# A three-layer decoder block: the routing step's counts, gate products and final sum are placed anew

### Which function is being tuned?

```python
x = x + attn(layernorm(x))            # gated convolution with an MLP
x = x + xattn(layernorm(x), ctx)      # 8 heads, 64 keys, softmax
h = layernorm(x).reshape(4096, 512)   # routed layer, 8 experts, capacity 512
probs = softmax(h @ Wg)
mask = one_hot(argmax(probs), 8)
gate = sum(probs * mask, axis=1)
locations = cumsum(mask, axis=0) - 1.0
mask = mask * (locations < 512)
out = gate * any(mask) * (h @ We + be)   # one We and be for all experts
x = x + out
```

### Which lines change?

The last part of a block (counting matmuls, gate, final sum, store) runs in the step after the routing products, `Y_AT = 8`, so the drain has one step more. `oh` has two buffers. The update of `seen` is done on GpSimd, after the final sum. `gf` and `gk` are `tensor_scalar` with `rden` as a per-row scalar. The orders inside a step are other ones on all engines.

```diff
-        oh, seen = cb_("oh", [P, E], BF16), cb_("seen", [P, E], BF16)
+        oh, seen = cb_("oh", [P, 2, E], BF16), cb_("seen", [P, E], BF16)
-        LN2_AT, T2_AT, S_AT, PV_AT, WE_AT = 2, 3, 4, 6, 7
-        STEPS_TAIL = WE_AT
+        LN2_AT, T2_AT, S_AT, PV_AT, WE_AT, Y_AT = 2, 3, 4, 6, 7, 8
+        STEPS_TAIL = Y_AT
 # SyncE: store of the finished block first, then the load into the same slot
+                y = j(Y_AT)
+                if real(y):
+                    sp.wait_ge(yb_done, y + 1)
+                    sp.dma_start(out_v[(b - 1) * BSUBS + k], xr[:, k, :]).then_inc(out_stored[k], 16)
                 if not isinstance(b, int):
                     sp.wait_ge(out_stored[k], 16 * b)
...
 # TensorE: T3 transposes go from before the scores product to after it
+                if real(w):
+                    pe.wait_ge(xn3_done, w + 1)
+                    at_least(pe, t3_lo, w)
+                    transpose4(T3_B, xn3[:, (k - WE_AT) % 2, :], t3_tr)
+                if real(y):
+                    pe.wait_ge(oh_done, y + 1)
+                    pe.wait_ge(seen_done, y + 1)
+                    pe.matmul(LOC_B[:, 0:E], tri[:, :], oh[:, (k - Y_AT) % 2, :], start=True, stop=False)
+                    pe.matmul(LOC_B[:, 0:E], ones_b[:, :], seen[:, :], start=False, stop=True)\
+                      .then_inc(loc_done, 1)
...
                     product3(pe, WE_B[:, :], pairs(x3, we_w, KD)).then_inc(we_done, 1)
-                    pe.wait_ge(oh_done, w + 1)
-                    at_least(pe, kept_done, w)
-                    pe.wait_ge(seen_done, w + 1)
-
-                    pe.matmul(LOC_B[:, 0:E], tri[:, :], oh[:, :], start=True, stop=False)
-                    pe.matmul(LOC_B[:, 0:E], ones_b[:, :], seen[:, :], start=False, stop=True)\
-                      .then_inc(loc_done, 1)
 # ScalarE: the exponential of the router (e8) now runs before normalise(p), the last of a step
...
 # GpSimd, order in a step: bias, factors(l), subtract(s), then
+                if real(l):
...
+                    r = xr[:, (k - LN2_AT) % RING, :]
+                    pool.tensor_tensor(r, r, bo_row[:, :], ALU.add).then_inc(bo_done, 1)
+                if real(y):
+                    pool.wait_ge(gk_done, y + 1)
+                    pool.wait_ge(seen_done, y + 1)
+                    pool.tensor_tensor(gbe[:, :], be_row[:, :], gf[:, :].to_broadcast([P, D]), ALU.mult)\
+                        .then_inc(gbe_done, 1)
+                    pool.wait_ge(gbe_done, y + 1)
+                    pool.wait_ge(y_done, y + 1)
+                    r = xr[:, k, :]
+                    pool.tensor_tensor(r, r, gbe[:, :], ALU.add).then_inc(yb_done, 1)
+                    pool.wait_ge(loc_done, y + 1)
+                    pool.tensor_tensor(seen[:, :], seen[:, :], oh[:, (k - Y_AT) % 2, :], ALU.add).then_inc(seen_done, 1)
                 if real(p):
                     factors(p, k % 2, va3, nm3, rs3, nb3, va3_done, nm3_done, rs3_done, xn3_done, nb3_done)
 # and last the product ex times rw; before, factors(p) came right after the subtract
...
 # VectorE, order in a step: prT, stats(l), x2T, scores and maximum, x3T, then
+                if real(y):
+                    dve.wait_ge(den_done, y + 1)
+                    dve.reciprocal(rden[:, :], den[:, :]).then_inc(rden_done, 1)
+                    dve.wait_ge(loc_done, y + 1)
+
+                    dve.scalar_tensor_tensor(kv[:, :], LOC_B[:, 0:E], float(CAP), oh[:, (k - Y_AT) % 2, :],
+                                             ALU.is_le, ALU.mult, accum_out=kept[:, :]).then_inc(kept_done, 1)
...
+                    dve.tensor_scalar(gf[:, :], kept[:, :], rden[:, :], None, ALU.mult)
+                    dve.tensor_scalar(gk[:, :], kept[:, :], rden[:, :], S_SCALE, ALU.mult, ALU.mult)\
+                       .then_inc(gk_done, 1)
+                    dve.wait_ge(we_done, y + 1)
+                    dve.wait_ge(gk_done, y + 1)
+                    r = xr[:, k, :]
+                    dve.scalar_tensor_tensor(r, WE_B[:, :], gk[:, :], r, ALU.mult, ALU.add).then_inc(y_done, 1)
 # then x2 and stats(p), the routing row (lm to oh), and su, ri, rw
...
-                    dve.tensor_tensor(seen[:, :], seen[:, :], oh[:, :], ALU.add).then_inc(seen_done, 1)
...
-                    dve.tensor_tensor(gf[:, :], kept[:, :], rden[:, :], ALU.mult)
-                    dve.scalar_tensor_tensor(gk[:, :], kept[:, :], S_SCALE, rden[:, :], ALU.mult, ALU.mult)\
-                       .then_inc(gk_done, 1)
```

More of the change, by code:

```diff
@@ L1129, in bass_decoder_kernel @@
                                                                  sem("eqp_done"), sem("pm_done"), sem("oh_done"))
-        seen_done, den_done, rden_done, kept_done = (sem("seen_done"), sem("den_done"), sem("rden_done"),
-                                                     sem("kept_done"))
+        den_done, rden_done, kept_done, seen_done = sem("den_done"), sem("rden_done"), sem("kept_done"), sem("seen_done")
         gk_done, y_done, gbe_done, yb_done = sem("gk_done"), sem("y_done"), sem("gbe_done"), sem("yb_done")
-        LN2_AT, T2_AT, S_AT, PV_AT, WE_AT = 2, 3, 4, 6, 7
-        STEPS_TAIL = WE_AT
+        LN2_AT, T2_AT, S_AT, PV_AT, WE_AT, Y_AT = 2, 3, 4, 6, 7, 8
+        STEPS_TAIL = Y_AT
         def real(j):
@@ L1176, in step @@
                       .then_inc(x1_landed[k], 16)
[L1177 to L1182, removed]
             steps(sp, step, lambda sp: sp.wait_ge(x1_stored, 16 * TILES))
@@ L1202, in step @@
             def step(b, k, j):
-                p, t, s, w = j(PV_AT), j(T2_AT), j(S_AT), j(WE_AT)
+                p, t, s, w, y = j(PV_AT), j(T2_AT), j(S_AT), j(WE_AT), j(Y_AT)
                 if real(p):
@@ L1213, in step @@
                     transpose4(T2_B, xn2[:, (k - T2_AT) % 2, :], t2_tr)
[L1214 to L1217, removed]
                 if real(s):
@@ L1295, in step @@
                        .then_inc(ex_done, 1)
-                if real(p):
-                    normalise(p, k % 2, xr[:, (k - PV_AT) % RING, :], xn3, rs3, nb3, nb3_done, t3_tr, xn3_done)
                 if real(w):
@@ L1304, in step @@
                                    accum_out=den[:, :]).then_inc(den_done, 1)
+                if real(p):
+                    normalise(p, k % 2, xr[:, (k - PV_AT) % RING, :], xn3, rs3, nb3, nb3_done, t3_tr, xn3_done)
                 if isinstance(b, int) and s == 2:
@@ L1321, in step @@
             def step(b, k, j):
-                l, t, s, p, w = j(LN2_AT), j(T2_AT), j(S_AT), j(PV_AT), j(WE_AT)
-                if fresh(l):
-                    factors(l - AHEAD, k % 2, va2, nm2, rs2, nb2, va2_done, nm2_done, rs2_done, xn2_done, nb2_done)
+                l, t, s, p, y = j(LN2_AT), j(T2_AT), j(S_AT), j(PV_AT), j(Y_AT)
                 if real(t):
@@ L1332, in step @@
                         .then_inc(bias_done, 1)
+                if fresh(l):
+                    factors(l - AHEAD, k % 2, va2, nm2, rs2, nb2, va2_done, nm2_done, rs2_done, xn2_done, nb2_done)
                 if real(s):
@@ L1338, in step @@
                                        ALU.subtract).then_inc(sub_done, 1)
+                if real(l):
+                    if fresh(l):
+                        pool.wait_ge(xn2_done, l - AHEAD + 1)
+                    else:
+                        pool.wait_ge(xn_done, TILES * SUBS + l + 1)
+                    r = xr[:, (k - LN2_AT) % RING, :]
[11 more added lines that the diff above has]
+                    pool.tensor_tensor(seen[:, :], seen[:, :], oh[:, (k - Y_AT) % 2, :], ALU.add).then_inc(seen_done, 1)
                 if real(p):
@@ L1346, in step @@
                                        ALU.mult).then_inc(pr_done, 1)
[L1347 to L1364, removed]
+            pool.wait_ge(w_landed["be"], 16)
             pool.wait_ge(c_mask, 1)
@@ L1401, in step @@
             def step(b, k, j):
-                l, t, s, p, w = j(LN2_AT), j(T2_AT), j(S_AT), j(PV_AT), j(WE_AT)
+                l, t, s, p, w, y = j(LN2_AT), j(T2_AT), j(S_AT), j(PV_AT), j(WE_AT), j(Y_AT)
                 if real(p):
                     lo_part(p, pt_hi, prT[:, (k - PV_AT) % 2], PT_B, pt_lo, PROB_SCALE)
[L1405 to L1408, removed]
                 if fresh(l):
@@ L1417, in step @@
                           va2_done, nb2_done)
+                if fresh(t):
+                    lo_part(t - AHEAD, t2_hi, x2T[:, (k - T2_AT) % 2], T2_B, t2_lo)
                 if real(s):
@@ L1425, in step @@
                                              ALU.mult, ALU.add).then_inc(sc_done, 1)
-                if real(s):
-                    q = (k - S_AT) % 2
                     dve.wait_ge(sc_done, s + 1)
@@ L1430, in step @@
                     dve.tensor_reduce(mx[:, q, :], sc[:, q, :, :], AX.X, ALU.max).then_inc(mx_done, 1)
+                if real(w):
+                    lo_part(w, t3_hi, x3T[:, (k - WE_AT) % 2], T3_B, t3_lo)
+                if real(y):
[4 more added lines that the diff above has]
```

(17 more changed lines are left out.)

### What does the profiler show before the change?

How to read it: one execution, slowest core, us unless ns; L and a number is a source line. 1 busy time by engine, 2 the same in 40 slices (tenths; PEclk the granted TensorE clock), 3 DMA queues, 4 the chain that set the end, 5 groups by cost and what they waited for, 6 DMA issues and landing times.

```text
span 1416.1 us, 20388 instructions
## 1 busy us (share of the span) xinstructions
PE 1324.4 (94%) x7112; PEld 688.7 (49%) x7112; DVE 896.7 (63%) x2075; ACT 473.1 (33%) x895; POOL 517.8 (37%) x509
## 2 busy tenths in 40 slices
PE   7889999999999999999999999999969888878896
PEld 5335544554554554554454455455424434434443
DVE  5866743852753773564484275285359989989995
ACT  1554431431422432342243143143223323323331
POOL 1003420430440331241143044033067767767773
PEclk9999999999999999999999999999999999999999
DMA  8770001001000100100100100103221111111100
GB/s 285 227 264 31 1 1 60 1 0 60 1 1 24 37 1 1 61 1 0 60 1 0 60 1 1 60 1 149 89 97 46 45 46 45 45 45 45 45 25 36
DMA packets 33288, 70.79 MB, mean 50 GB/s; under 512 B 4016, under 2 KB 12976, under 8 KB 30256
## 3 DMA queue, kind: packets, MB, share of 16 engines
q1 hardware_dynamic: 33200, 69.65, 14.0%
HBM read 44.48 MB, written 25.17 MB: 49 GB/s over the span
## 4 chain that ended last, share of the span: by engine, by line
PE 64%; DVE 25%; issue 4%; DMA 3%; ACT 2%; POOL 1%; SPq 1%; DVEq 0%; POOLq 0%; ACTq 0%
PE bank L67 20%; PE bank L69 20%; PE bank L68 20%; DVE bn L1386 3%; DVE gk L1477 2%; DVE seen L1472 2%; DVE xs L1435 2%; DVE prT L1398 1%; DVE xs L1482 1%; DVE sc L1423 1%; DVE su L1455 1%; DVE x3T L1398 1%; DMA vw_scratch<-xT 1%; DVE x2T L1398 1%; PE bank L172 1%
## 5 line engine op out<-in xcount | busy, mean ns | idle before, releaser
L67 PE MATMUL bank<-xT,in_w 128*128 128x512 f16 x512 | 194.0, 379 | 1.7 <-DVE xT L209 1.7
L69 PE MATMUL bank<-xT,in_w 128*128 128x512 f16 x512 | 194.0, 379 | 0.0
L68 PE MATMUL bank<-xT,in_w 128*128 128x512 f16 x512 | 194.0, 379 | 0.0
L1051 POOL TENSOR_TENSOR hsum<-hsum,hh 128x512 f32<-128x512 f32 x56 | 71.3, 1273 | 208.9 <-DVE hh L950 208.9
L1046 POOL TENSOR_TENSOR hsum<-zero,hh 128x512 f32<-128x512 f32 x8 | 10.2, 1274 | 354.5 <-DVE hh L950 354.5
L1272 ACT ACTIVATE xn<-xs,nb,rs 128x512 f32<-128x512 f32 x60 | 48.9, 814 | 190.6 <-POOL nb L1319 190.5
L954 DVE SCALAR_TENSOR_TENSOR hT<-hh,hT 128x512 f16<-128x512 f32 x64 | 77.4, 1209 | 44.5 <-ACT hT L876 44.5
L67 PE MATMUL bank<-hT,conv_fc_w 128*128 128x512 f16 x256 | 97.0, 379 | 0.0
L68 PE MATMUL bank<-hT,conv_fc_w 128*128 128x512 f16 x256 | 97.0, 379 | 0.0
L69 PE MATMUL bank<-hT,conv_fc_w 128*128 128x512 f16 x256 | 97.0, 379 | 0.0
L67 PE MATMUL bank<-out_w,hT 128*128 128x512 f16 x256 | 97.0, 379 | 0.0
(11 more groups left out here) (233 smaller groups left out, 3227.9 us busy)
## 6 DMA issues: line engine op xcount, KB each, us to landing
xs<-in_x_dram SPq DMA_DIRECT2D x8, 1024.0 KB, 5.2
x_scratch<-xs SPq DMA_DIRECT2D x8, 1024.0 KB, 3.9
out_dram<-xs SPq DMA_DIRECT2D x32, 256.0 KB, 2.0
xs<-x_scratch SPq DMA_DIRECT2D x24, 256.0 KB, 3.1
m_scratch<-raw SPq DMA_DIRECT2D x16, 256.0 KB, 2.8
vw_scratch<-xT SPq DMA_DIRECT2D x16, 256.0 KB, 3.8
in_w<-m_scratch SPq DMA_DIRECT2D x4, 1024.0 KB, 7.0
conv_fc_w<-vw_scratch SPq DMA_DIRECT2D x4, 1024.0 KB, 7.0
```

Source lines behind the costliest of these rows:

```text
L67: pe.matmul(out, l_hi, r_hi, start=start and n == 0, stop=False)
L68: pe.matmul(out, l_hi, r_lo, start=False, stop=False)
L69: mm = pe.matmul(out, l_lo, r_hi, start=False, stop=stop and n == last)
L1051: pool.tensor_tensor(hsum[:, :], hsum[:, :], hh[:, g % 2, :], ALU.add).then_inc(h_sum, 1)
```

### How long did it take before?

| what | value |
|---|---|
| profiled execution, span | 1416.1 us |
| busy over the span: PE, DVE, POOL, ACT | 94%, 63%, 37%, 33% |
| busy in 1180 to 1230 us (50 us): PE, DVE, POOL, ACT | 43.2, 47.4, 37.4, 17.4 us |
| TensorE, last stage: start to start of two large matmuls | 0.216 us |
| TensorE, 12 transposes of a step, first start to the next product | 1.34 us |
| POOL factors: rs, then nb, one instruction each | 550, 194 ns |
| ACT normalise; ACT copy of the transposed probabilities | 814, 583 ns |
| DVE remainders prT, x2T; scores sc; maximum mx | 681, 681, 689, 686 ns |
| DVE statistics bn; tensor_scalar rw, va, oh | 690, 231, 144, 231 ns |

### What happened to the run time?

Faster: a run takes 1.5% less time than it did.

The kernel after the change takes 1393.06 us, the median of 4 runs (1391.93 to 1397.87), beside 1414.32 us for the kernel before: a ratio of 0.9846 with a 95% interval of 0.9819 to 0.9874. It is 1.5% faster, 21 us.

The account below looks back on a forecast made before the run. VectorE was taken to pace the last stage before, a circle over GpSimd, ScalarE and VectorE after. 18 us over 28 full steps plus 2 us at start and drain gave 1415 - 20 = 1395 us; predicted 1394, range 1372 to 1404 us.

Parts of the forecast that it names:

- Two SBUF tensors make VectorE wait: In the last stage gk (1054 ns) and the count (917 ns) wait for GpSimd; ending this saves 2.0 us a step.
- The circle: Last stage, from maximum over GpSimd, ScalarE and VectorE to the next maximum: about 10.7 us a step instead of 11.34.
- The other way: Last stage: one-scalar products still wait for GpSimd's bo add, the circle closes at 11.5 us, 1420 us; chance of slower 0.03.
- TensorE's 9.5 us: Last stage, if the circle is looser: TensorE's matmuls, transposes and small products set the step, giving about 1365 us.
- VectorE's own step: VectorE's work in a step of the last stage, 2.0 us less after the change: about 9.3 us.
- The steps outside the steady one: Start and drain of the kernel: 2 us gained, on top of 18 us over the 28 full steps.

### Why was the prediction right in time and in mechanism, and wrong outside the steady step?

**The main cause.** The kernel became 21 us faster mainly because two tiny VectorE instructions no longer wait for GpSimd, about 2 us a step, and the step fell no further than from 11.34 to 10.66 us because the new order of the work closes a circle over GpSimd, ScalarE and VectorE. The full steps gave 16 us in the profiled pair; 9.4 us more came at the two turns of the loop, for a cause that stays open, and start and drain cost 6.1 us. The evidence: with the old order and only the gate products rewritten to one tensor input the kernel took 1374.8 us (ratio 0.970), with the count moved as well 1374.0 us, against 1393.1 us for the whole change (0.985). And with the whole change, but GpSimd's two factor instructions ahead of its final add, it took 1370.0 and 1373.9 us in two sessions, with VectorE's idle time of 1.07 us a step gone. Whether the new order alone would have ended the two waits was not run: with the whole change but two-tensor gates the kernel took 1398.4 us at an unchanged step, as the gate products then fell beside the end of a GpSimd operation.

**Two SBUF tensors make VectorE wait: right.** The forecast was that gk's 1054 ns and the count's 917 ns are waits for the GpSimd operation beside them. With one tensor gk took 0.20 us while GpSimd worked on; with the count moved away and gf left in its old form, gf took 0.90 us in the count's place and ended when GpSimd's operation ended. The Trainium skill, page "SBUF — State Buffer", section "Who interferes with whom", says that a VectorE instruction with two SBUF inputs contends with a GpSimd instruction that reads SBUF, and that whichever issues first blocks the other; the traces agree, with 159 ns for a count that began 0.02 us ahead of GpSimd's operation and 1014 ns for one that began 0.05 us behind. The forecast put gk at 0.1 us; it measured 0.2. One SBUF tensor is not a safe form at every width, though: the one-tensor `oh` of 8 columns took 231 ns before and takes about 320 ns in the changed kernel, once 995, ending with GpSimd's final add, while gf and gk of one column ran in 0.2 us beside GpSimd.

**The circle: right.** The forecast step was 10.7 us, from 5.6 us on GpSimd, 1.3 us on ScalarE, 3.65 us on VectorE and 0.15 us of hand-overs. Measured: 10.66 us; GpSimd took 5.54 us from the start of the subtract to the end of the factors (1209.36 to 1214.90), and VectorE 3.68 us from the start of the remainder to the end of the maximum; ScalarE took 1.29 us. The other way, that the one-tensor products still wait, did not happen.

**What would rule without the circle: not TensorE alone, as far as the runs show.** The forecast was that TensorE's 9.5 us rules once the circle is looser. The fastest kernels have steps of 9.69 us (old order, one-tensor gates) and 9.71 us (whole change, factors ahead of the final add). In the first GpSimd's own circle is as long as the step, and with the count's 0.16 us added to GpSimd the step grew to 9.85 us while TensorE's work stayed the same. In the second TensorE is busy 49.2 of 50 us and VectorE has next to no idle time; which of them sets the step is not shown. VectorE's own step was forecast at 9.3 us and is 10.66 - 1.07 = 9.59 us, 0.1 us of it the longer `oh`.

**The steps outside the steady one: wrong, and the errors cancelled.** The forecast's sum was 28 full steps for 18 us and 2 us more gained at the start and the drain. The traces have 24 full steps at 0.67 us, 16.1 us: the number of steps was too high. The start and the drain did not gain 2 us but lost 6.1: GpSimd began 10.6 us behind the memset of the counts, since its wait for `be` had moved ahead of all its work, of which 2.8 us remained after filling, and one more step in the drain with a longer last full step cost 3.3 us. Against that stood a gain that the prediction doesn't have: 9.4 us at the two turns of the loop, where VectorE had stood 3.6 us waiting for its own issue. Together that is 19.4 us for the 20 us forecast. Without the turns it would have been 10 us, 1405 us in place of 1394: the total owes much to luck, the step of 10.66 us does not.

**What stays open.** Why the stall at the turns went is not settled. Each of the kernels with the old order has it, with or without the count on VectorE, and none with the new. The Trainium skill, page "Runtime: NRT & Kernel Launch", section "Instruction fetch mechanics", says that a taken branch whose target is not in the window that is held makes the engine fetch it first. The profile is compatible with that: the small instruction queue has 37 packets in each of the four kernels with the stall, and 27 in each undisturbed profile without it. But what in the new order brings the number down was not tried.

### What carries over to other kernels?

When a tiny VectorE instruction lasts as long as the big GpSimd operation beside it, count its SBUF tensors and try the one-tensor form first, alone, before anything is moved; here that one edit of two lines was worth twice the whole change, though a part of it came because the count happened to start 0.07 us sooner beside GpSimd and escaped its own wait. Before work is put into a new order, follow the circle that runs from one engine's result of this step to the same result of the next, because freed time is only worth what the slowest circle leaves. In an engine's fixed order, what another engine waits for goes ahead of what only a store waits for.

### What was not expected of the hardware?

- Whether a two-tensor instruction waits is a matter of 0.02 to 0.05 us. Over the full steps the count of 8 values on VectorE had a median of 1014 ns in the kernel before and 159 ns in the kernel with one-tensor gates, though neither it nor its neighbours on GpSimd were edited.
- VectorE can slip in between two GpSimd operations that follow each other at once: gk with two tensors took 0.15 us right behind a gf that had waited, and the next GpSimd operation started on time.
- The wait moves to the next candidate. With the count gone from VectorE, the next two-tensor instruction took 0.90 us instead of 0.15.
- One SBUF tensor does not always keep VectorE free of the wait. In the drain of the kernel after, the one-tensor `oh` of 8 columns began 0.29 us behind GpSimd's final add and lasted until it ended; alone it takes 231 ns. These are VectorE's line and GpSimd's:

```profile
1381.54 0.99 DVE L1465 TENSOR_SCALAR oh<-eqp,pm 128x8 bf16<-128x8 f32 x1
...
1381.25 1.26 POOL L1350 TENSOR_TENSOR xs<-xs,gbe 128x512 f32<-128x512 f32 x1
```

- A turn of the loop cost the old order 3.2 to 3.6 us on VectorE and the new order nothing that can be seen there.
